# Row sums of two attention chunks taken one visit later, and a semaphore for each buffer of DMA sums

### What does this kernel compute?

```python
q = (x @ wq).reshape(b, s, NH, HD)          # 32 heads of 32
k = (x @ wk).reshape(b, s, NKV, HD)         # 8 heads, repeated 4 times
v = (x @ wv).reshape(b, s, NKV, HD)
scores = jnp.einsum('bihd,bjhd->bhij', q, k) * SCALE
scores = jnp.where(causal, scores, jnp.finfo(scores.dtype).min)
attn = jax.nn.softmax(scores, axis=-1)      # divides by the row sums
out = jnp.einsum('bhij,bjhd->bihd', attn, v)
return out.reshape(b, s, NH * HD) @ wo
```

### What was edited?

The event "Y" of the chunks of 8 and 12 key tiles moves from the first visit to the values of the next chunk (its key tiles 0 and 1) to the second (2 and 3), as that of the chunk of 4 key tiles already was. "Y" of the chunk of 16 key tiles stays at the first visit of the next group. The events L1 to L4, I and N of those two chunks move with it by the same number of tiles. The semaphore that counts the accumulating DMAs becomes two, one for each `dma_added` buffer, and the counts are made for each by itself.

```diff
 for _c in range(CPB):
-    _t = weighed_at((_c + 1) % CPB, 0 if _c else 2) + (0 if _c + 1 < CPB else NTG)
+    _t = weighed_at(_c + 1, 2) if _c + 1 < CPB else weighed_at(0, 0) + NTG
     event(_t, "Y", _c)
     event(_t + 4, "L1", _c)
     event(_t + 12, "I", _c)
...
-NDMA = sum(len(a) - 1 for a in DMA_ADDS if a)
+NDMA = [sum(len(a) - 1 for a in DMA_ADDS[par::2] if a) for par in range(2)]
...
 def dma_adds_through(c, j):
-    return sum(max(0, len(a) - 1) for a in DMA_ADDS[:c]) + sum(1 for t in DMA_ADDS[c][1:] if t <= j)
+    return sum(max(0, len(a) - 1) for a in DMA_ADDS[c % 2:c:2]) + sum(1 for t in DMA_ADDS[c][1:] if t <= j)
...
-        dma_done = sem("a_dma_done")
+        dma_done = [sem(f"a_dma_done{i}") for i in range(2)]
...
-                    wait_apart(pool, dma_done, n.lin(16 * NDMA, 16 * (dma_adds_through(c, j) - 1)), passed_pool)
-                pool.dma_start(dma_added[c % 2][:, :, q0:CH], probs_of(c, j)[:, :, q0:CH], accum_op=ALU.add).then_inc(dma_done, 16)
+                    wait_apart(pool, dma_done[c % 2], n.lin(16 * NDMA[c % 2], 16 * (dma_adds_through(c, j) - 1)), passed_pool)
+                pool.dma_start(dma_added[c % 2][:, :, q0:CH], probs_of(c, j)[:, :, q0:CH], accum_op=ALU.add) \
+                    .then_inc(dma_done[c % 2], 16)
...
-                    pe.wait_ge(dma_done, n.lin(16 * NDMA, 16 * (dma_adds_through(cc, NJG) - back * NDMA)))
+                    added_of, par = dma_adds_through(cc, NJG), cc % 2
+                    pe.wait_ge(dma_done[par], n.lin(16 * NDMA[par], 16 * (added_of - back * NDMA[par])))
...
-                                        act.wait_ge(dma_done, n.lin(16 * NDMA, 16 * (dma_adds_through(cb, jb) - back * NDMA)))
+                                        added_of, par = dma_adds_through(cb, jb), cb % 2
+                                        act.wait_ge(dma_done[par], n.lin(16 * NDMA[par], 16 * (added_of - back * NDMA[par])))
```

### What does the profiler show before the change?

How to read it: one execution, slowest core, us unless ns; L and a number is a source line. 1 busy time by engine, 2 the same in 40 slices (tenths; PEclk the granted TensorE clock), 3 DMA queues, 4 the chain that set the end, 5 groups by cost and what they waited for, 6 DMA issues and landing times. The chain is left out here.

```text
span 3403.1 us, 51307 instructions
## 1 busy us (share of the span) xinstructions
PE 3266.6 (96%) x18048; PEld 2193.0 (64%) x18048; DVE 1877.9 (55%) x4622; ACT 1441.0 (42%) x2658; POOL 1357.8 (40%) x549
## 2 busy tenths in 40 slices
PE   6999999799999999999999999999997999989999
PEld 5888888655555555555555555555552788878887
DVE  5333332287777777777777777777771322223333
ACT  3221121046666666666666666666665211100000
POOL 0000000046766766776676677667666000000000
PEclk9999999899999999999999999999998999999999
DMA  6555554345665656566565656656664544435554
GB/s 229 161 161 159 171 175 143 110 97 123 131 143 124 140 128 135 128 136 143 122 139 130 137 131 131 139 128 137 134 150 114 176 147 140 140 130 194 196 188 171
DMA packets 283503, 494.53 MB, mean 145 GB/s; under 512 B 40864, under 2 KB 156576, under 8 KB 263328
## 3 DMA queue, kind: packets, MB, share of 16 engines
q1 hardware_dynamic: 260256, 333.04, 32.9%
q0 software_dynamic: 20736, 151.00, 22.1%
q10 hardware_dynamic: 2304, 7.87, 0.7%
HBM read 205.03 MB, written 134.74 MB: 100 GB/s over the span
## 5 line engine op out<-in xcount | busy, mean ns | idle before, releaser
L882 POOL TENSOR_TENSOR added<-added,probs 128x2048 f32<-128x2048 f32 (+3 forms) x320 | 1177.0, 3678 | 863.5 <-PE o_ps L953 812.4
L1061 DVE TENSOR_REDUCE row_max<-rows_ps 128x1 f32<-128x512 f32 x1536 | 994.1, 682 | 262.4 <-PE rows_ps L915 259.5
L1035 ACT ACTIVATE probs<-cols_ps 128x512 f32<-128x512 f32 x1728 | 922.3, 610 | 329.1 <-PE cols_ps L997 295.8
L1065 DVE CUSTOM_DVE_ANT_0 masked_rows<-rows_ps,tri 128x128 bf16<-128x128 f32 (+3 forms) x1024 | 482.1, 482 | 221.5 <-PE rows_ps L915 219.1
L915 PE MATMUL rows_ps<-k_st,q_st 96*128 96x512 f32 (+3 forms) x1536 | 527.0, 372 | 26.4 <-DMA q_st<-scratch_q_hi 17.0
L997 PE MATMUL cols_ps<-q_st,k_st 97*128 97x512 f32 x1248 | 519.6, 423 | 0.6
L953 PE MATMUL o_ps<-probs,v_st 128*32 128x512 f32 (+3 forms) x4224 | 429.4, 523 | 0.0
L997 PE MATMUL cols_ps<-q_st_last,k_st 97*128 97x512 f32 x928 | 382.5, 426 | 7.0 <-ACT dma_added L1035 3.1
L915 PEld LDWEIGHTS rows_ps<-k_st,q_st 96*128 96x128 f32 x1536 | 295.3, 193 | 117.0 <-DVE row_max L1061 46.3
L915 PE MATMUL rows_ps<-k_st,q_st_last 96*128 96x512 f32 (+3 forms) x1024 | 366.4, 384 | 2.7 <-DVE row_max L1061 0.4
L997 PEld LDWEIGHTS cols_ps<-q_st,k_st 97*128 97x128 f32 x1248 | 236.6, 190 | 171.2 <-issue 107.4
(11 more groups left out here) (113 smaller groups left out, 3799.9 us busy)
## 6 DMA issues: line engine op xcount, KB each, us to landing
dma_added<-probs POOLq DMA_DIRECT2D x144, 1024.0 KB, 7.4
q_st<-scratch_q_hi SPq DMA_DIRECT2D x96, 256.0 KB, 5.5
x_sb<-in_x SPq DMA_DIRECT2D x32, 512.0 KB, 3.9
scratch_xt_hi<-xt_hi SPq DMA_DIRECT2D x32, 512.0 KB, 6.0
scratch_xt_lo<-xt_lo SPq DMA_DIRECT2D x32, 512.0 KB, 6.7
scratch_q_hi<-out_hi SPq DMA_DIRECT2D x64, 256.0 KB, 2.4
scratch_q_lo<-out_lo SPq DMA_DIRECT2D x64, 256.0 KB, 2.9
l_sb<-scratch_l_inv SPq DMA_DIRECT2D x256, 64.0 KB, 4.3
```

The costliest lines, as they stand in the source:

```text
L882: nc.gpsimd.tensor_tensor(total[:, :, q0:CH], total[:, :, q0:CH], probs_of(c, j)[:, :, q0:CH], ALU.add).then_inc(pool_added, 1)
L1035: nc.scalar.activation(probs_of(c, j)[:, :, i * P:(i + 1) * P], cols_ps[cols_slot(AT_T[t])][:, :].rearrange("p (h q) -> p h q", h=NREP), A ...
L1061: nc.vector.tensor_reduce(into, bank[:, :], AX.X, ALU.max).then_inc(rows_free, 1)
L1065: nc.vector.tensor_tensor_reduce(masked_rows[rows_slot(k)][:, 0:keys], bank[:, 0:keys], tri[:, CH - keys:CH], 1.0, MASKED, ALU.add, ALU.ma ...
```

### What were the times without the change?

| | |
|---|---|
| time, median of 3 | 3402.35 us (3400.29 to 3406.72) |
| profiled execution: own time / span | 3404.86 us / 3403.1 us |
| granted TensorE clock, mean | 0.985 of full speed |
| TensorE matmul busy | 3266.6 us (96%) |
| VectorE busy | 1877.9 us (55%) |
| ScalarE busy | 1441.0 us (42%) |
| GpSimd busy | 1357.8 us (40%) |

### Faster or slower?

About level: a run takes 0.32% less time than it did.

With the change the kernel takes 3394.95 us (median of 20 runs, 3388.92 to 3416.39; the longest had a mean granted clock of 0.934, all others of 0.982 to 0.985), against 3406.88 us (median of 20) for the kernel before. The ratio is 0.9968, with a 95% interval from 0.9959 to 0.9978. So it is faster by 0.32%: the medians differ by 11.9 us, less than half of the 26 us that were forecast. The profiled execution has a span of 3391.0 us beside the 3403.1 us of before, 12.1 us less. TensorE's matmuls are busy for 3268.2 us (before 3266.6), although no matmul was added.

The account below looks back on a forecast made before the run. The prediction took TensorE to bound the attention stage: 3402.35 us less 27.9 us of stops gives 3374.5 us, and 2 us kept for stops returning in other waits gives 3376 us, between 3368 and 3390 in 8 of 10 cases.

Parts of the forecast that it names:

- The stops before the row sums: Attention stage, line 970: TensorE waits 27.9 us in 16 pieces, about one per group of heads, for GpSimd's last four sums.
- the later row sums: Chunk of 12 key tiles: row sums 8 score tiles later, so 7.0 us, more than the longest stop of 4.5 us.
- the normalisation that leaves its place ahead of the additions: On GpSimd, the normalisation of the chunk before moves behind the last sum, letting the sums end up to 2.5 us sooner.
- the term for stops that come back in other waits: TensorE's other waits: 2 us kept for returning stops, taking the forecast from 3374.5 to 3376 us.
- Its move brings nothing: Chunk of 8 key tiles: it shows no stop of its own, so moving its row sums gains nothing.
- SyncE's in-order queue: Later moves of the sums might block the shift row's move: 45 us at 1.4 us each, about 3419 us; slower 0.04.
- The sum of 27.9 us: Price of all stops before the row sums of line 970, taken off 3402.35 us to give 3374.5 us.
- The two semaphores: Counts of the accumulating DMAs: two semaphores let counts of two chunks overlap and cost nothing.

### Why was the prediction right in its direction and wrong in its size?

**The stops before the row sums were read rightly in the main.** The prediction said that TensorE's 27.9 us of idle time before the row sums of the chunk of 12 key tiles come from GpSimd's last additions, and that 8 score tiles, 7 us, cover them. With the change one stop of 2.5 us is left, 25.4 us went. But only 15 of the 16 stops, about 25 us, were that chunk's (the first group has none); the 16th, 2.9 us, stood before the row sums of the chunk of 16 in the last group, which don't move. So the sum took off 2.9 us too much there. The prediction named two reasons, the later row sums and the normalisation that leaves its place ahead of the additions. Either is enough: the stops went when the chunk of 12 alone was moved, and when the chunk of 8 alone was moved.

**The step that failed is the term for stops that come back in other waits, put at 2 us.** About 20 us came back. Putting one store behind the DMA of the row sums took the profiled span from 3391.0 to 3370.6 us. Of these 20.4 us, 12.2 are TensorE's new wait for row maxima (12.4 us with the change, 0.2 without). Some 6.4 us are four falls of its clock to 1.2 GHz behind such stops: the time from the reciprocal of the chunk of 8 to that of the chunk of 12 was 36.2 to 36.4 us in just these four groups and 34.6 to 34.7 in all others but the first (36.6) and the last (24.8), whose programs differ. The rest, 1.8 us, isn't attributed.

The kernel before also measured 3406.9 us in the longer series, 4.5 us above the 3402.35 that the sum started from. That is a part of the distance between 3376 and 3395 us, but none of the shortfall of the gain, 12 us against 26.

**The main cause of the small gain:** the move of the chunk of 8 key tiles. It puts the DMA that carries its row sums to VectorE behind a store that waits for GpSimd, in SyncE's in-order program. In the group looked at the DMA is issued 4.7 us after its data are there; VectorE stands up to 2.1 us at the reciprocal, and TensorE, whose next bank of row scores VectorE hasn't read, stands with it. Where only the chunk of 12 was moved the kernel took 3376.2 us (ratio 0.9908), where only the chunk of 8 was moved 3398.1 us (0.9978), with both 3395.0 us (0.9968, from the longer series), and with both and the store behind the DMA 3371.3 us (0.9900). With the store left ahead, and only the reciprocal and the steps that follow it put 3.5 us later, the kernel took 3371.1 us (0.9898). The late DMA also stands just behind an accumulating DMA of 1 MB and takes 6.9 to 7.5 us to its reader. The move of the store takes it out of that place as well, and how much each of the two counts was not tried.

**"Its move brings nothing" for the chunk of 8 was the false statement behind that term.** It was judged by its own stop, of which there was none, and not by the steps that move along with it. Moved alone it took away the 15 stops and made a new wait of 11 us. The prediction did name SyncE's in-order queue as the way to lose, but for another transfer: it feared for the move of the shift row of the last chunk, whose wait fell from 2.7 to 0.6 us (with the chunk of 12 alone moved it did grow, to 5.2). The program's list of steps alone shows the crossing: the store of the chunk of 4 stands at score tile 17 of the chunk of 12, and the DMA of the row sums moves from tile 14 to tile 22.

**The sum of 27.9 us was also too small as a price of the stops.** With the new wait cured, the spans differ by 32.5 us (3403.1 to 3370.6), and the medians by 34. The list of waits gives 23.8 us for the stops (27.9 less the 4.1 left) and 2.1 us for the move of the shift row, and one clock fall of the kernel before adds about 1.7 us. That is 27.6; some 5 us are found in no wait. They are spread evenly: a group of the cured kernel takes 117.4 us from the reciprocal of its chunk of 4 to the next group's, and in the kernel before, 12 of the groups 3 to 15 took 0.27 to 0.36 us more than that and their listed stops and shift-row waits together (the 13th 0.64). Why isn't known. The prediction's 3376 us is near the time with the chunk of 12 alone moved, but not for its reasons.

**The two semaphores** were said to cost nothing. They are in all kernels tried, and were not tried alone; nothing in the traces speaks against it.

### What carries over to other kernels?

When a step moves in a software-pipelined program, list for every in-order queue which steps it now overtakes or falls behind, and ask what each of these waits for; a DMA whose data are there still inherits the waits of all that stands ahead of it. A small transfer that feeds a busy engine belongs ahead of stores that nobody waits for, and its consumer at a distance that covers issue and landing (here 7.5 us from issue). Price a stop of a saturated TensorE above its idle time: the clock may fall behind it, which cost about 1.6 us each time here.

### What did the runs show of the hardware?

- The clock fell behind some stops only, and their recorded length doesn't tell which. With the change it fell after recorded stops of 2.04, 1.78, 1.70 and 1.59 us, but not after 1.60 and 1.80 us; before the change it stayed at 1.00 behind stops of up to 2.7 us and fell behind that of 4.5 us. Each of these falls lasted about 3.4 us.
- A DMA of 8 KB issued just behind an accumulating DMA of 1 MB took 6.9 to 7.5 us to its waiting reader (1355.02 to 1361.91, 1113.11 to 1120.59), about as long as the 1 MB itself (median 7.6 us), while stores of the same 8 KB had a median of 1.4 us. That the large one holds the small one back wasn't tried by itself.
- A wait that the trace called "issue" in the kernel before was called a wait for GpSimd's sum in two of the experiments (the chunk of 8 alone moved; both moved with the store put behind), at the same instruction, the first row-sum matmul of the last group's chunk of 16.
